# Attention in slots: the two products for v move from slots 9 and 1 to slots 11 and 3

**Profiler page.** How to read it: one execution, slowest core, us unless ns; L and a number is a source line. 1 busy time by engine, 2 the same in 40 slices (tenths; PEclk the granted TensorE clock), 3 DMA queues, 4 the chain that set the end, 5 groups by cost and what they waited for, 6 DMA issues and landing times. The chain is left out here.

```text
span 1230.9 us, 21364 instructions
## 1 busy us (share of the span) xinstructions
PE 948.4 (77%) x6336; PEld 620.1 (50%) x6336; DVE 981.4 (80%) x1748; ACT 542.7 (44%) x1693; POOL 357.9 (29%) x485
## 2 busy tenths in 40 slices
PE   0486589897989798976468777777774599999996
PEld 0364466665666566644223332322231477777774
DVE  7655569896989698988569999999999586666664
ACT  0444577876887688777222222222221122222221
POOL 0000001010111011101148888888886011100011
PEclk9988799998999899986779999999998699999998
DMA  8137662433243324251022111121110501111100
GB/s 344 64 84 223 216 222 70 131 80 100 73 128 78 107 72 132 74 180 35 17 61 69 56 56 56 57 60 57 56 58 17 196 2 52 52 52 51 52 19 35
DMA packets 85117, 109.01 MB, mean 89 GB/s; under 512 B 9120, under 2 KB 70784, under 8 KB 83104
## 3 DMA queue, kind: packets, MB, share of 16 engines
q1 hardware_dynamic: 72640, 95.28, 25.6%
q10 hardware_dynamic: 12384, 12.58, 2.9%
HBM read 69.95 MB, written 21.10 MB: 74 GB/s over the span
## 5 line engine op out<-in xcount | busy, mean ns | idle before, releaser
L528 ACT ACTIVATE probs<-ps_s,neg_bias 128x256 f32<-128x256 f32 x512 | 236.0, 474 | 112.2 <-DVE neg_bias L636 74.4
L628 DVE TENSOR_REDUCE row_max<-ps_s 128x4 f32<-128x1024 f32 x128 | 156.2, 1220 | 72.2 <-PE ps_s L398 71.8
L802 PE MATMUL ps_conv<-prod_hi,toep 128*128 128x512 f16 x448 | 110.1, 387 | 86.9 <-DVE prod L893 48.1
L409 PE MATMUL ps_p<-x_hi,w_qkv 128*128 128x256 f16 x896 | 164.4, 282 | 14.4 <-DVE qk L648 10.0
L1095 PE MATMUL ps_h<-y_hi,ternary 128*128 128x256 f16 x704 | 159.7, 274 | 2.9 <-DVE y_lo L1252 2.9
L1095 PE MATMUL ps_h<-y_lo,ternary 128*128 128x256 f16 x704 | 159.6, 274 | 0.0
L596 POOL TENSOR_TENSOR o_lo<-o_whole,o_hi 128x256 f16<-128x256 f32 x32 | 21.9, 684 | 411.1 <-ACT o_hi L553 411.1
L833 ACT CAST prod_hi<-prod 128x1024 f16<-128x1024 f32 x32 | 33.4, 1045 | 242.1 <-DVE prod L893 230.0
L409 PE MATMUL ps_p<-x_lo,w_qkv 128*128 128x256 f16 x448 | 126.1, 281 | 0.0
L893 DVE TENSOR_TENSOR prod<-y1T,w_qkv 128x1024 f32 (+1 forms) x64 | 121.6, 1938 | 0.0
L802 PEld LDWEIGHTS ps_conv<-prod_hi,toep 128*128 128x128 f16 x448 | 39.9, 99 | 155.7 <-DVE prod L893 62.4
(11 more groups left out here) (151 smaller groups left out, 1981.7 us busy)
## 6 DMA issues: line engine op xcount, KB each, us to landing
stack<-qk SPq DMA_DIRECT2D x384, 64.0 KB, 2.0
w_chunk<-in_wffn SPq DMA_DIRECT2D x8, 1056.0 KB, 8.3
toeplitz<-filt_halves_dram ACTq DMA_DIRECT2D x8, 1024.0 KB
toep<-toeplitz SPq DMA_DIRECT2D x32, 256.0 KB, 2.7
w_part<-in_wffn SPq DMA_DIRECT2D x32, 176.0 KB, 2.4
x_stage<-in_xT SPq DMA_DIRECT2D x4, 1024.0 KB, 8.9
w_stage<-in_wproj SPq DMA_DIRECT2D x4, 1024.0 KB, 16.5
xT<-in_xT SPq DMA_DIRECT2D x8, 512.0 KB, 3.4
```

What stands on the lines that cost most here:

```text
L409: ins = pe.matmul(pair_sum(slot, now)[:, i, :], w4(w, w_at + i)[:, c, blk * P:blk * P + P], x[:, 1 - par, c * S:c * S + S], start=(c == 0 ...
L528: ins = act.activation(probs[:, slot % 4, w, s, :], ps_s[:, 2 * (slot % 2) + w, s, :], ACT.Exp, bias=neg_bias[:, slot % 2, w, s:s + 1], sc ...
L628: dve.tensor_reduce(row_max[:, hp], ps_s[:, 2 * hp:2 * hp + 2], AX, ALU.max).then_inc(max_done, 1)
L802: ins = pe.matmul(ps[:, par, lb, :], w, products[:, par, mb * B:mb * B + B].rearrange("p b i j -> p (b i j)"), start=all(x[0] != lb for x ...
```

**Old kernel.**

| | before |
|---|---|
| time, median of 3 runs | 1231.49 us (1231.19 to 1232.32) |
| profiled execution | 1232.67 us, span 1230.9 us |
| granted TensorE clock, mean of the span | 0.94 |
| 300 to 360 us: PE, DVE, ACT busy | 54.16, 53.77, 49.54 us of 60 |
| 240 to 300 us: PE, DVE, ACT busy | 50.20, 47.49, 43.33 us of 60 |
| one matmul of a v product, median | 379 ns (pipelined: it ends later than the next one starts) |

**Task.**

```python
q1, k1, q2, k2, v = (heads(x @ w.T) for w in (q1_w, k1_w, q2_w, k2_w, v_w))
attn1 = softmax(q1 @ k1^T / sqrt(32)); attn2 = softmax(q2 @ k2^T / sqrt(32))
out = (attn1 - lam * attn2) @ v
x = layernorm(x + out @ o_w.T)
```

**Patch.** Two constants. The v product of the first rows is issued, and copied out, in slot 11 in place of 9, that of the second rows in slot 3 in place of 1. Its waits, its operands and the order within a slot stay as they are; in both new slots it stands ahead of products with v.

```diff
 O_SLOTS, RESID_SLOTS, STATS_SLOTS, Y1_SLOTS, YT_SLOTS = (5, 7), (6, 8), (7, 9), (11, 12), (13, 15)
-V_FIRST, V_SECOND = 9, 1
+V_FIRST, V_SECOND = 11, 3
 SUM_SLOTS = (8, 10, 13)
```

**Effect.** The edit cost 1.2% of the run time.

| | before | after |
|---|---|---|
| time, median | 1231.65 us (4 runs, 1231.19 to 1232.32) | 1246.03 us (4 runs, 1244.69 to 1249.63) |
| ratio, with its 95% interval | | 1.0121 (1.0098 to 1.0144) |
| profiled execution, span | 1232.67 us, 1230.9 us | 1245.04 us, 1243.2 us |
| granted TensorE clock, mean | 0.94 | 0.94 |

The change makes the kernel 14.4 us slower by the medians; the two profiled spans differ by 12.3 us.

What follows compares the result with a forecast made beforehand. TensorE in slots 0 to 7 and VectorE in slots 8 to 15 were taken as the limit by turns. Six full steps lose 6 x 0.86 = 5.2 us, first and last together nothing to 1 us, giving 1236.6 us, range 1228.5 to 1240.

Steps and rivals of the forecast that it cites:

- the first product's move: In slot 11 the product hides a 1.60 us wait, but VectorE is the limit there; level, 0.1 us lost.
- the last step: Last step, with fewer such waits; estimated together with the first at nothing to 1 us.
- the second product's move: From slot 1 to 3: slot 2 starts 1.05 us sooner, slot 3's products with v 0.76 us later.
- The strongest way to the other side: VectorE's earlier row maxima in slots 2 and 3 spare slot 8; half a microsecond a step gives 1228 us; faster: 0.22.

**Why the prediction was wrong in size.**

The forecast was slower, at 1236.6 us with a top of 1240: 5.2 us for the six full steps on 1231.49, without the 0 to 1 us that it allowed for the first and the last step. The kernel took 1246.03 us, 14.4 us more than before. The way was right; the first product's move and the last step were counted at next to nothing, and the clock was not counted at all.

**The main cause.** The v product of 2.60 us was not only work: in slots 9 and 1 it covered the time that VectorE and ScalarE need between a head's scores and the next pair of q and k products. Moved to slots 11 and 3 it covers the wait of the products with v, but leaves that gap open, and is longer than the wait that it covers. In one full step, from one head's scores to the next head's, slot 1 became 1.69 us shorter (3.47 to 1.78), slot 2 0.65 us longer (3.50 to 4.15) and slot 3 1.88 us longer (2.95 to 4.83): 0.84 us lost. TensorE's waits for the products with v fell from 25.6 to 10.5 us; those for VectorE's rest of the pair rose from 8.6 to 22.0, and those for ScalarE's copies of the transposes from 11.2 to 20.8: 7.9 us more in the balance. Over the attention (166 to 594 us before, 166 to 606 after) TensorE's idle time rose from 61.8 to 69.1 us and its busy time, with the same work, from 366.2 to 370.9; VectorE's waits for scores rose from 59.4 to 71.0 us. With the first product moved alone the kernel lost 5.8 us, with the second alone 9.3, which add up to the whole. With the same twelve extra matmuls of 8 columns a step in both kernels, so that their programs were equally long, the move cost 12.8 us (1224.81 to 1237.63).

**Right in its mechanism: the second product's move.** The forecast took 2.60 us out of slot 1, gave back 1.55 us as an opened wait, and hid only 0.8 us in slot 3, for 0.76 us a full step, 4.6 us in six. In the trace of the changed kernel the pair of slot 2 starts at 358.39 in a step that began 4.58 us later, so at 353.81 on the old scale, where 353.8 was forecast. The products with v came 0.86 us later. From slot 0 to slot 6 the six full steps lost 4.6 us together; that the sums agree so well is partly luck. Steps 2, 4 and 6 lost 0.6 us each, as VectorE took the scores of slot 4 only 0.29 us after their end in the kernel before and had that much to spare, and steps 1, 3 and 5 lost 0.8 to 1.1. With the second product moved alone the kernel took 1241.22 us, and the same stretch of the six steps lost 6.0 us.

**Wrong: the first product's move, counted as level with 0.1 us lost.** The argument was that VectorE has no idle time from slot 8 to the end of the step, so that TensorE's order does not matter there. An engine without idle time can still be fed just in time. In the kernel before the scores of slot 12 ended at 333.72 us and VectorE took them at 333.78: 0.06 us of slack. The rows of TensorE and VectorE before:

```profile
333.12 0.60 PE L398 MATMUL ps_s<-stack 96*128 96x256 f16 x4
333.78 1.22 DVE L628 TENSOR_REDUCE row_max<-ps_s 128x4 f32<-128x1024 f32 x1
```

Behind the v product the products with v started at 336.02 in place of 331.41 us, in a step that ran 4.11 us late by slot 8, so 0.50 us later, and so did these scores; VectorE waited 0.40 us where it had not, and its row maxima came 0.49 us later. Between slots 6 and 13 five full steps lost 0.47 to 0.49 us each and the first 2.15, as its clock fell too: 4.6 us in six steps, where 0.6 was forecast. With the first product moved alone the kernel took 1237.76 us, 5.8 us more. This is the term that was mis-sized most.

**Left out: the granted clock.** The opened waits can cost more than their length. In the first full step of the changed kernel the pair of slot 10 starts behind a wait of 1.44 us:

```profile
202.01 0.28 PE L409 MATMUL ps_p<-x_hi,w_qkv 128*128 128x256 f16 x1 [1.44 <-DVE qk L648]
...
206.31 0.60 PE L478 MATMUL ps_t<-ident,mixed 128*128 128x128 f32 x4
```

Its 24 matmuls take 4.30 us; in the kernel before the same 24 took 2.62:

```profile
202.42 0.27 PE L409 MATMUL ps_p<-x_hi,w_qkv 128*128 128x256 f16 x1
...
205.04 0.60 PE L478 MATMUL ps_t<-ident,mixed 128*128 128x128 f32 x4
```

The view by stretches (busy us and counts of PE, PEld, DVE, ACT and POOL, then the granted clock, the DMA share and GB/s) has the clock of these 4 us, after:

```profile
198.00:202.00 4.00, 2.03 (x17) 1.42 (x15) 4.00 (x9) 3.08 (x12) 1.01 (x2) 1.00 0.45 100
202.00:206.00 4.00, 3.99 (x22) 2.94 (x23) 3.85 (x11) 2.87 (x11) 1.05 (x5) 0.57 0.43 147
```

and before:

```profile
198.00:202.00 4.00, 3.99 (x26) 2.29 (x25) 4.00 (x9) 3.09 (x12) 1.01 (x2) 1.00 0.45 102
202.00:206.00 4.00, 4.00 (x38) 3.45 (x35) 3.85 (x11) 3.35 (x12) 1.05 (x5) 1.00 0.43 145
```

TensorE was busy for 2.03 us of the 4 before the fall, where it had been busy for 3.99, and most of the pair then ran at 1.2 GHz in place of 2.4. Not every such wait is followed by a fall: later full steps have waits of 1.43 us at full clock. The Trainium skill, "TensorE: Matmul & The Clock Gate", section "HAM oscillation — how this bites in real kernels", tells of a kernel whose matmuls start at half rate again behind each wait for a transfer. This trace agrees for the stretch above, with 4.30 us in place of 2.62, though the wait of 1.44 us here is shorter than the waits told of there, and it does not agree for every wait of this kernel.

**Wrong: the last step**, put at nothing to 1 us together with the first. It projects nothing, TensorE idles much in it, and its clock falls in both kernels, in other places: before the change on the products with v of slot 3, which took 1.93 us where 1.07 is usual. After the change the stretch of half clock lies on the v product of slot 3:

```profile
546.66 0.63 PE L381 MATMUL ps_g<-w_qkv,x_hi 128*128 128x512 f16 x1
...
551.30 1.07 PE L465 MATMUL ps_o<-mixedT,v 128*32 128x256 f32 x16
```

That is 4.64 us for 2.60 us of work, with the products with v right behind it. The step lost 3.4 us in all. With the second product moved alone its first part ran slow as well, 3.56 us (544.66 to 548.22), and that step lost 0.9: how much is lost there changes with where the half clock falls, and is no fixed price of the move. The steps ahead of the full ones gave 0.8 us back in this execution.

**The strongest way to the other side** was that VectorE's earlier row maxima in slots 2 and 3 would get ahead enough that the late products no longer delay slot 8. They did come earlier (1.03 us by slot 3 in step 4), but slot 4 was then 0.6 us behind slot 0, as its scores stand behind the long slot 3.

**What hiding a wait is worth** was shown by issuing the v products behind the products with v in the same slots: 1267.99 us, 22 us more than in front. The place in front is the better one of the two; the slots are wrong.

**What stays open.** Filling slots 9 and 1 with half a v product again was worth 3.4 us over filling them with matmuls of 8 columns (1234.23 and 1237.63 us, beside 1231.92 and 1231.40 of the kernel before in the same sessions), and its trace has no fall of the clock between 170 and 400 us. The two traces part where the clock fell with the small ones and not with the fill: from slot 10 to 13 of step 2 they lost 2.1 and 0.5 us (granted clock 0.63 and 1.00 between 262 and 266 us), and from slot 0 to 1 of step 3 they gained 3.1 and 4.7 us on the kernel before (0.80 and 1.00 between 288 and 292 us). That is in line with the clock as the reason, but the fill also shifts the waits, and no run told the two apart. How much of the 14.4 us is the clock's is open too: the rise of 4.6 us in TensorE's busy time is partly half clock, 1.7 us of it in the pair above.

**What to carry to other kernels.**

Before moving a block of work into a slot with a visible wait, ask which chain it covers where it stands: here 2.60 us hid a wait of 1.60 us in one slot and opened 0.55 + 1.43 us in another. An engine without idle time does not make delays of its supplier free; look at how long its next input has been ready when it takes it (here 0.06 us). When an experiment adds instructions, run a control that adds as many to both kernels and makes them small, or a change of program length is taken for the effect.

**What the runs showed of the hardware that was not expected.**

Extra matmuls of 8 columns in two slots of a step made the kernel before faster, from 1231.4 to 1224.81 us. The pause of 2.27 us that nothing in the profile releases ("issue"), at the start of a loop pass, was gone, and the pair behind it ran less of its time at half clock: the row maxima of slot 1 came 3.1 us earlier, against the kernel before, in the second pass and 3.4 us more in the third. What makes the pause no run set apart, but the profile has a trace of it: its instruction queue q8 moved 47 blocks of 16 KB in each of the five kernels without extra matmuls, which all have the pause, and 45 in each of the three with them, which have none. In the kernel before such a block was fetched from 285.04 us on, for 1.31 us, and TensorE stood still from 285.39 to 287.66. That fits a wait for instructions, whose blocks lie otherwise in the longer program; it is not shown to be one.
